# A fused transformer block: POOL's front operations held behind normalises, PE work reordered around the heads and the logits, key blocks and last store shared

**Profile.** One profiled execution on the slowest core, in us unless ns is written; L12 is line 12 of the kernel. 1 busy time (PEld: TensorE's weight loads), 2 busy tenths in 40 slices (PEclk: granted clock), 3 DMA queues, 4 the chain that ended last, 5 costly groups with the idle time before them and its releaser, 6 DMA issues.

```text
span 175.0 us, 3572 instructions
## 1 busy us (share of the span) xinstructions
PE 143.6 (82%) x1271; PEld 102.7 (59%) x1271; DVE 141.2 (81%) x489; ACT 85.1 (49%) x182; POOL 80.3 (46%) x99
## 2 busy tenths in 40 slices
PE   0399999899699668879879938999997999999800
PEld 0155555353444435657545927889996779797800
DVE  0899999877949999999947899399806998979792
ACT  3047889554556622339599443869236023232300
POOL 3417972225955567502285089234860020262940
PEclk9999999999999999999999997899999999999975
DMA  3999981000000001011356000000000000011132
GB/s 97 327 355 337 434 352 53 0 0 4 0 2 0 4 0 60 0 35 29 105 138 118 6 4 0 0 4 0 4 0 0 0 0 7 0 26 38 26 93 60
DMA packets 10355, 11.88 MB, mean 68 GB/s; under 512 B 1209, under 2 KB 8257, under 8 KB 10081
## 3 DMA queue, kind: packets, MB, share of 16 engines
q1 hardware_dynamic: 10050, 11.65, 20.9%
q10 hardware_dynamic: 288, 0.01, 0.1%
HBM read 9.56 MB, written 2.10 MB: 67 GB/s over the span
## 4 chain that ended last, share of the span: by engine, by line
PE 44%; DVE 33%; issue 6%; POOL 6%; ACT 4%; DMA 3%; SPq 1%; DVEq 0%; POOLq 0%; ACTq 0%
PE ps L742 38%; DVE xn L1204 11%; DVE stats L1192 4%; PE ps L750 4%; DMA wT<-in_xattn_w 3%; POOL rstd L354 2%; DVE mv L1196 2%; DVE xT L1440 2%; DVE vo L1261 2%; ACT xT L589 2%; POOL xn L481 1%; POOL ctxv L480 1%; ACT hT L579 1%; DVE veps L1199 1%; DVE x L1254 1%
## 5 line engine op out<-in xcount | busy, mean ns | idle before, releaser
L354 POOL TENSOR_TENSOR rstd<-veps,minus_half 128x4 f32<-128x4 f32 x19 | 19.4, 1024 | 41.2 <-DVE veps L1199 41.1
L742 PE MATMUL ps<-wc,ctxT 128*128 128x128 f32 x256 | 30.6, 276 | 0.8 <-ACT vmT L725 0.8
L742 PEld LDWEIGHTS ps<-wc,ctxT 128*128 128x128 f32 x256 | 29.5, 192 | 1.1 <-issue 1.0
L1204 DVE TENSOR_SCALAR xn<-x,mv,rstd 128x128 f32<-128x128 f32 x64 | 27.0, 534 | 2.6 <-POOL rstd L354 2.2
L1506 DVE COPY_PREDICATED vmT<-kept,ps 128x256 f32<-128x256 int16 x56 | 20.4, 437 | 3.9 <-PE ps L742 1.7
L1192 DVE BATCH_NORM_STATS2 stats<-x 128x6 f32<-128x128 f32 x80 | 17.4, 280 | 4.8 <-DMA x<-in_x 4.2
L360 POOL TENSOR_TENSOR rstd<-veps,minus_half 128x4 f32<-128x4 f32 x5 | 5.2, 1034 | 31.7 <-DVE veps L1199 31.7
L742 PE MATMUL ps<-xT,w1c 128*128 128x512 f32 x32 | 16.8, 618 | 0.0
L742 PE MATMUL ps<-ctxT,wT 128*128 128x512 f32 x16 | 10.3, 746 | 7.1 <-DMA wT<-in_xattn_w 7.1
L750 PE MATMUL ps<-ident,xn 128*128 128x128 f32 x64 | 10.7, 291 | 6.5 <-DVE xn L1204 6.4
L750 PEld LDWEIGHTS ps<-ident,xn 128*128 128x128 f32 x64 | 7.4, 145 | 13.5 <-DVE xn L1204 11.1
(11 more groups left out here) (158 smaller groups left out, 308.6 us busy)
## 6 DMA issues: line engine op xcount, KB each, us to landing
w1T<-in_w1b SPq DMA_DIRECT2D x1, 2064.0 KB, 13.0
w2s<-in_w SPq DMA_DIRECT2D x1, 2048.0 KB, 17.5
x<-in_x SPq DMA_DIRECT2D x4, 256.0 KB, 4.9
ctxT<-in_ctx_cols SPq DMA_DIRECT2D x4, 256.0 KB, 5.9
ctxv<-in_ctx SPq DMA_DIRECT2D x4, 256.0 KB, 7.6
x_rows<-x SPq DMA_DIRECT2D x4, 256.0 KB, 2.3
x<-x_rows SPq DMA_DIRECT2D x4, 256.0 KB, 4.9
out<-xn SPq DMA_DIRECT2D x16, 64.0 KB, 1.8
```

Source lines behind the costliest of these rows:

```text
L354: nc.gpsimd.tensor_tensor(rstd[:, grp(g)], veps[:, grp(g)], minus_half[:, :], ALU.pow).then_inc(rstd_ready[s], 1)
L742: return nc.tensor.matmul(o, lhsT, rhs, start=start, stop=stop)
L1204: ins = nc.vector.tensor_scalar(dst[:, t, :], src[:, t, :], mv[:, t, 0:1], rstd[:, t:t + 1], ALU.subtract, ALU.mult)
```

**Old kernel.**

| | before |
|---|---|
| time, median of 2 | 177.09 us |
| profiled execution: time / span | 176.83 us / 175.0 us |
| granted TensorE clock, mean | 0.972 |
| busy: PE / VectorE / ScalarE / POOL | 143.6 / 141.2 / 85.1 / 80.3 us |
| chain that ended last | PE 44%, DVE 33%, issue 6%, POOL 6%, ACT 4%, DMA 3% |

**Computes.**

```python
x = x + tanh(g_xattn[0]) * xattn0(layernorm(x), ctx, ctx, mask)      # stage A: softmax(q k^T / 4) v, 64 keys, masked
x = x + tanh(g_ffn[0])   * ffn0(layernorm(x))                        # stage B: x U1 V1 + b1, gelu, U2 V2 + b2 (rank 32)
x = x + tanh(g_xattn[1]) * xattn1(layernorm(x), ctx)                 # stage C: 16 heads of 8, 64 keys per batch, each head its own 4
x = x + tanh(g_ffn[1])   * block(layernorm(x))                       # stage D
# block(x), x: 32 x 64 x 128
y1 = ln(x + mha(x), ln1)          # 4 heads of 32; attention runs over the first axis (32 long)
# mixture of experts on y1: softmax gate, best of 8 experts, 256 tokens per expert kept
#   h = y1 @ w1[e] + b1[e]; y = h @ w2[e] + b2[e]; out = gate * y, or 0 beyond the capacity
y2 = ln(y1 + moe(y1), ln2)
```

**Change tried.** On POOL, the masks, the bias additions and the zeroing of the first half are given other places, most of them behind a wait until a certain group has been normalised. The last weight pair (`wc_half(3, ...)`) is multiplied ahead of the first heads' values, as soon as the first group's shifted scores have been taken, in other PSUM banks. In the routing part PE takes the logits ahead of most experts: two experts instead of four stand before the last logits. The last group's store is issued half by SyncE and half by ScalarE. ScalarE builds two of the four heads' key blocks of group 1 instead of four, and VectorE the other two.

```diff
-JOB_BANK = (5, 4, 7, 4, 7, 5, 7, 5, 5, 4, 5, 3, 2, 3)
+JOB_BANK = (5, 4, 7, 4, 7, 5, 7, 5, 5, 4, 5, 0, 1, 2)
@@ sync
-                for k in range(4):
+                for k in range(4 if g < G - 1 else 2):
                     sp.dma_start(ov[k][:, grp(g), :], res[L * k:L * k + L, grp(g), :]).then_inc(stored, 16)
@@ gpsimd
             mask_heads(kmT, J_KT, 1)
             add_b2(0)
             rsqrt(B, 1)
+
+            pool.wait_ge(norm_ready[B], 2)
+            add_b2(1)
             rsqrt(B, 2)
+            pool.wait_ge(norm_ready[B], 3)
+            mask_heads(kmT, J_KT, 2)
             rsqrt(B, 3)
+            pool.wait_ge(norm_ready[B], 4)
+            add_b2(2)
             rsqrt(C, 0)
-            mask_heads(kmT, J_KT, 2)
-            mask_heads(kmT, J_KT, 3)
-            add_b2(1)
-            add_b2(2)
+            pool.wait_ge(norm_ready[C], 1)
             add_b2(3)
             rsqrt(C, 1)
+            mask_heads(kmT, J_KT, 3)
             mask_heads(vmT, J_VT, 2)
             rsqrt(C, 2)
             pool.wait_ge(low_out_filled, G)
+            pool.wait_ge(norm_ready[C], 3)
             zero_keys(0)
-            zero_keys(1)
             rsqrt(C, 3)
+            pool.wait_ge(norm_ready[C], 4)
             pool.wait_ge(ld_bc, 16 * 4)
             nc.gpsimd.tensor_scalar(l2gb[:, :], l2gb[:, :], gates[:, 3:4], None, ALU.mult).then_inc(moe_const, 1)
             after(nc.gpsimd.tensor_scalar(l2bb[:, :], l2bb[:, :], gates[:, 3:4], None, ALU.mult))
-            zero_keys(2)
-            zero_keys(3)
+            zero_keys(1)
             mask_heads(vmT, J_VT, 3)
             rsqrt(SA, 0)
+            pool.wait_ge(norm_ready[SA], 1)
+            zero_keys(2)
             rsqrt(SA, 1)
+            pool.wait_ge(norm_ready[SA], 2)
+            zero_keys(3)
             rsqrt(SA, 2)
             rsqrt(SA, 3)
@@ scalar
-                for h in range(H1 if g < 2 else 2):
+                for h in range(H1 if g == 0 else 2):
@@
             exp_d(2)
+            take_wc(3)
             exp_d(3)
             take_heads(0)
-            take_wc(3)
             take_back(0)
@@
+            act.wait_ge(last_res_ready, 1)
+            for k in (2, 3):
+                nc.scalar.dma_start(ov[k][:, grp(G - 1), :], res[L * k:L * k + L, grp(G - 1), :]).then_inc(stored, 16)
@@ tensor
             pe.wait_ge(kd_ready, 2)
+            pe.wait_ge(kd_half_ready, 1)
             keys_d(2)
             query_d(2)
             query_d(3)
             pe.wait_ge(kd_ready, 3)
-            pe.wait_ge(kd_half_ready, 1)
+            pe.wait_ge(kd_half_ready, 2)
             keys_d(3)
@@
-            pe.wait_ge(kd_half_ready, 2)
+            pe.wait_ge(kd_half_ready, 3)
@@
+            pe.wait_ge(sd_shifted, 1)
+            wc_half(3, 0)
+            wc_half(3, 1)
+            head_values(0)
             pe.wait_ge(sd_shifted, G)
-            wc_half(3, 0)
-            head_values(0)
-            wc_half(3, 1)
             back_job(0)
+            back_job(1)
             head_values(1)
             output_rows(0)
-            back_job(1)
             head_values(2)
+            pe.wait_ge(prep_taken, J_BACK + 1)
             output_rows(1)
             head_values(3)
+            pe.wait_ge(prep_taken, J_BACK + 2)
             output_rows(2)
             hat_transposes(0)
-            pe.wait_ge(prep_taken, J_BACK + 2)
             output_rows(3)
             nc.tensor.transpose(ps[0:E, 5, 0:P], wcT[:, :, P], ident[:, :]).then_inc(c8_filled, 1)
-            expert(0)
             logits(0)
             hat_transposes(1)
-            expert(1)
+            expert(0)
             logits(1)
             hat_transposes(2)
-            expert(2)
+            expert(1)
+            hat_transposes(3)
             logits(2)
-            hat_transposes(3)
-            expert(3)
             logits(3).then_inc(lg_filled, 1)
             pe.wait_ge(moe_const, 5)
             pe.wait_ge(c8_ready, 1)
             mm(ps[:, 5, P:2 * P], rep8[:, :, :].rearrange("e t f -> e (t f)"), c8[:, :]).then_inc(rep_filled, 1)
-            expert(4)
+            expert(2)
+            expert(3)
@@
-            for i in range(5, G * E):
+            for i in range(4, G * E):
@@ vector
             normalise(SA, 3, x3, xn)
+            take_key_blocks(1)
             take_key_blocks(2)
             take_key_blocks(3)
```

More of the change, by code:

```diff
@@ L256, in program @@
         op_rows = ps[:, 0:G, :].rearrange("p g (t n) -> p (g t) n", n=D)
+        ov = out.rearrange("l (j k) d -> k l j d", k=4)
         def seqs(buf, j):
@@ L277, in _ @@
         def _(sp):
-            ov = out.rearrange("l (j k) d -> k l j d", k=4)
             rv = x3_rows.rearrange("l (j k) d -> k l j d", k=4)
```

**Estimate beforehand.** The front, up to about 90 us, was taken as shared closely between VectorE and PE. Gains of 3.5 + 2.2 + 1.5 + 0.8 = 8.0 us gave 169.1 us, stated as 169.5, range 166 to 173.3 us.

**After the run.** Run time went down by 2.9%.

| | before | after |
|---|---|---|
| time, median | 178.34 us (10 runs, 175.32 to 179.27) | 171.76 us (11 runs, 170.0 to 172.14) |
| ratio after / before | | 0.9712, 95% interval 0.9659 to 0.9764 |
| profiled execution: time / span | 176.83 / 175.0 us | 170.89 / 169.1 us |
| busy: PE / VectorE / ScalarE / POOL | 143.6 / 141.2 / 85.1 / 80.3 us | 141.9 / 135.1 / 84.1 / 80.0 us |

The kernel is faster by 2.9%, about 5.1 us. The medians lie 6.6 us apart, since the ratio compares fast runs alone. (The median of before rose from 177.09 us as more runs of it came in.) The two profiled spans differ by 5.9 us. The normalise of stage B that stands first in the earlier trace rows starts at 34.33 us before and 34.26 us after, so up to there the two traces run together and can be compared place by place.

A forecast was written before the change was run, and what follows sets the result against it.

The forecast's parts named there:

- Mechanism of the front: Front, to about 90 us: normalises of 1.02 us undisturbed stretch to 4.97 and 4.06 us while POOL runs masks and additions.
- the second long stretch: Front: 4.06 us normalise beside POOL's masks and bias additions, a maximum blocked inside; about 2.6 us back for VectorE.
- How much of it reaches the end: Front: PE's 1.66 us wait makes the worst normalise worth about 2 us, idle time about 3.5 us; together 5.5 us.
- The charge for the last zeroing: Front: the last zeroing starts only after the second SA normalise, as ScalarE is about to build key blocks; 1.6 us lost.
- the front's term: Front, up to about 90 us: 5.5 us gained less charges of 1.6 and 0.4 us, so 3.5 us.
- The charge for the key blocks: Front: VectorE's half of group 1's key blocks comes late; 0.4 us lost.
- The heads: Before the heads' values: weight pair fills PE's 3.57 us wait, first values no longer queue behind it; about 2.2 us gained.
- the weight pair now fills that wait: Heads: the weight pair runs during PE's 3.57 us wait for all shifted scores; step behind the 2.2 us gain.
- The routing: Path to last logits: two experts of 0.96 us each leave it, 1.9 us, less 0.4 us given back; 1.5 us gained.
- Count matmuls behind two experts: Routing: PE gives back 0.4 us when the count matmuls queue behind the two experts moved off the logits' path.
- The store: Last store: four issues from one queue become two each on two; about 0.8 us gained.
- The slower outcome: POOL falls behind, rsqrts and last zeroing late in every group, front's gain and 6 us more lost: about 178 us; slower 0.03.

**Why the prediction was right in its direction and its range, and 2.3 us too low.**

The forecast was 169.5 us, 166 to 173.3, faster by over 2% with 0.89. Measured were 171.76 us and a ratio of 0.9712, where 169.5 of 177.09 us would have been 0.957. The sum of four gains was 8.0 us: 3.5 in the front, 2.2 in the heads, 1.5 in the routing, 0.8 at the store. The profiles show 5.9 us, namely 2.8, 1.0, 1.5 and 0.6; the ratio gives about 5.1 us.

**The main cause of the faster kernel.** It has two halves of about 3 us each. In the front, the stages up to the start of the heads, POOL's masks, additions and zeroings no longer run beside VectorE's normalises, and the chain reaches the second SA normalise 5.67 us earlier, of which 2.82 us are left at the start of the heads' scores. Behind it, PE's new order gives 0.97 us in the heads and 1.52 us in the routing, and the shared store 0.6 us. With POOL's order alone the kernel ran at 0.9883 of before (0.9799 to 0.9967), with all but POOL's order at 0.9763 (0.9674 to 0.9851), and its median of 174.6 us is 2.8 us above the 171.76 us of both together.

**Mechanism of the front: right.** The forecast said that a normalise is long because POOL works beside it. Before, each of four tensor_scalars of 128x128 f32 took 1.30 us where one alone takes 0.34 us. With one wait of the change taken out again, so that a single addition of 1.27 us met four of them, one lasted 1.29 us and the other three 0.33 us. So a tensor_scalar from SBUF to SBUF does not run slowly beside POOL, it stands until POOL's operation has ended, and with POOL's operations back to back each one meets a new one. The Trainium skill, "SBUF — State Buffer", section "Who interferes with whom", states this as a rule: the two engines share a pair of ports, which a tensor_scalar in a two-port mode or a GpSimd operation holds for its whole length while the other "fully blocks". The traces agree, at 1.29 and 1.27 us. The same section of the Trainium skill says that tensor_reduce never takes part in this on trn2. A maximum that ran wholly beside the zeroings before the change took 0.41 us, which agrees:

```profile
65.22 3.69 POOL L381 MEMSET hT<- 128x2048 f32 x2
67.88 0.41 DVE L1274 TENSOR_REDUCE mx<-ps 128x64 f32<-128x256 f32 x1
```

**One detail was wrong:** I had read that the second long stretch, the normalise of 4.06 us, ran beside masks and additions and that a maximum was blocked in it. POOL ran two zeroings there. The longest instruction is a tensor_scalar of 1.91 us, as long as a zeroing (7.5/4 = 1.9 us), and the maximum stood behind it. The size of that stretch's gain did not depend on it.

**How much of it reaches the end: right.** I had cut the 8 us that VectorE gets back to 5.5 us, since PE waited only 1.66 us for the worst normalise and had 3.5 us of idle time later. Measured: 1.89 us at the first place and 5.67 us in all.

**The charge for the last zeroing, which now starts late: too small.** Forecast 1.6 us, measured 2.26 us. It waits for the second SA normalise, ScalarE waits 2.5 us for it before its first key blocks, and the transposed probabilities that PE needs stand behind these. When the last zeroing was put right behind the third, the kernel took 169.2 us instead of 171.76, and the last residual of stage C came 2.4 us earlier. This is the change's own largest loss, and most of what the front's term lacks.

**The charge for the key blocks that VectorE now builds for ScalarE: 0.4 us forecast, 0.59 us measured,** 0.43 us when ScalarE was given all four blocks again. VectorE reaches its half only after the last normalise.

**The heads: the term that was most off, 2.2 us forecast, 0.97 us in the profile.** The step "the weight pair now fills that wait" holds: the 3.57 us wait is gone and ScalarE takes the first heads' output 5.3 us earlier (103.24 instead of 108.56 us), of which 2.8 us came from the front. But a wait of 2.31 us comes behind it, for ScalarE, which the forecast did not name, and in the profiled execution the granted clock then was 0.67 and 0.50 in two stretches of 2 us. The second heads' values took 1.64 us and the first output rows 2.08 us, instead of 1.17 and 1.16. In the kernel with all but POOL's order the same wait left the clock at 1.00, and the heads gained 2.5 us. The step that was off is that the forecast held no charge for the clock behind the filled wait, and so came near only where it stayed at 2.4 GHz. The kernel before has such a fall in its own heads (0.50 from 108 to 110 us), where the first heads' values took 1.74 instead of 1.17 us; without these 0.57 us the gain at a full clock would be about 1.9 us, an estimate from these rows. What such falls do to the time shows in the twelve executions of the changed kernel: the four with a mean granted clock of 0.977 to 0.98, the profiled one among them, took 170.89 to 171.39 us, the five with 0.959 to 0.961 took 171.96 to 172.14 us, and the other three (0.952, 0.971, 0.967) 171.76, 171.09 and 170.0 us. Whether filler work for PE in the new wait would keep the clock up for certain is open: with it the heads were quick in the profile (22.18 instead of 23.72 us), but the median time was the same.

**The routing: right.** Two experts off the path to the last logits: 1.9 us forecast, 1.97 measured. Count matmuls behind two experts: 0.4 forecast, 0.45 measured. The expert stage behind kept its length to the hundredth, 36.63 us from `kept` to the last result.

**The store: 0.8 forecast, 0.6 measured.** Four issues from one queue took 1.77 us; two and two take 0.80 and 0.86 us, side by side. The issue time halves, which is 0.9 us, but from the end of the last issue to the end of the span there are now 2.0 us instead of 1.7. The Trainium skill, "DMA: Bandwidth & Descriptors", section "Issuing engines are not separate DMA queues", says that a second issuing engine saves only the sequencer's time for the issue; the trace agrees, since no more than those 0.9 us was gained.

The slower outcome that was held against the forecast, POOL too late for everybody, happened once and not in every group: rsqrts did not come late, one zeroing did.

**What to carry to other kernels.**

- A wait that moves an operation out of the way also makes it late for whoever consumes it. Check each moved operation against its consumer: here one memset of 1.8 us behind one wait too many cost 2.3 us, and put some 4 us earlier it made the kernel 2.6 us faster.
- When a long PE wait is filled, look at the next one. Behind a remaining wait of 2.3 us the clock fell in some executions and not in others, and in the heads of one profile that cost 1.5 us against another in which it stayed up (23.72 and 22.18 us).

**What the runs showed of the hardware that was not expected.**

The granted clock fell after the same PE wait in some executions and not in others: after the 2.33 us wait before stage C's last values it fell with POOL's order alone and with the filler, and not in the changed kernel; after the 2.31 us wait in the heads it fell in the changed kernel and not in the one with all but POOL's order. Where it fell, two stretches of 2 us stood at 0.67 and 0.50 (changed kernel, 106 to 110 us). In the kernel with all but POOL's order it stood at 0.50 from 130 to 132 us, and PE had been busy before for 1.93 of the 2 us from 126 to 128:

```profile
126.00:128.00 2.00, 1.93 (x18) 1.82 (x16) 0.00 (x0) 0.78 (x1) 2.00 (x3) 1.00 0.00 0
128.00:130.00 2.00, 2.00 (x14) 1.87 (x14) 1.64 (x6) 1.34 (x5) 0.55 (x1) 0.85 0.00 0
130.00:132.00 2.00, 2.00 (x19) 1.94 (x18) 0.65 (x3) 0.00 (x0) 0.00 (x0) 0.50 0.00 0
```

PE's work there was the logits' matmuls, of 8 columns each. One profile of a kernel is then not enough to price 1 us near such a wait.

Even a tensor_scalar of 128x4 elements stands behind POOL: beside a mask of 1.27 us VectorE's `veps` took 1.06 us instead of 0.17 us, both before and after the change.
